# A node group laid out four neighbouring nodes to a partition, and its normalisation shared three tiles to one between ScalarE and VectorE

**Trace summary.** The page is one execution under the profiler, slowest core; times in us unless marked ns, Lnnn a source line. Parts: engine busy times, 40 slices in busy tenths (PEclk is TensorE's granted clock), DMA queues, the critical chain, the costliest instruction groups (busy, mean ns, idle before and its releaser), DMA issues.

```text
span 1421.4 us, 35160 instructions
## 1 busy us (share of the span) xinstructions
PE 1240.9 (87%) x6715; PEld 835.0 (59%) x6715; DVE 1290.6 (91%) x5278; ACT 779.3 (55%) x2306; POOL 960.2 (68%) x1253
## 2 busy tenths in 40 slices
PE   0649999999999999698898989589999999999995
PEld 0514444444444444466666667368888888888874
DVE  3739999999999999699999999449999999999998
ACT  0014333433344333366666667338777777787876
POOL 3637777777777774567776777567677777776732
PEclk9879999999999999799999999679999999999997
DMA  2272332323333332599999999388988888899872
GB/s 54 39 107 71 81 75 69 82 71 73 76 69 80 75 68 61 150 269 260 261 260 258 269 262 242 94 198 231 231 230 226 227 232 223 223 233 230 227 207 64
DMA packets 430864, 229.70 MB, mean 162 GB/s; under 512 B 57470, under 2 KB 419935, under 8 KB 430816
## 3 DMA queue, kind: packets, MB, share of 16 engines
q1 hardware_dynamic: 257248, 123.06, 35.9%
q10 hardware_dynamic: 154752, 76.82, 18.6%
q0 software_dynamic: 18816, 29.33, 9.3%
HBM read 147.63 MB, written 81.46 MB: 161 GB/s over the span
## 4 chain that ended last, share of the span: by engine, by line


## 5 line engine op out<-in xcount | busy, mean ns | idle before, releaser
L1249 PE MATMUL bank<-basis_sb,xg_t 128*128 128x512 f32 x784 | 382.7, 610 | 27.3 <-DVE msgs L939 25.7
L1451 ACT ACTIVATE seeds<-bank,coef 128x128 f32<-128x128 f32 x588 | 166.9, 366 | 306.8 <-PE bank L1249 273.8
L1476 ACT ACTIVATE marks<-marks,shift,rstd 128x128 f32<-128x128 f32 x588 | 256.6, 487 | 28.5 <-DVE shift L1193 23.9
L761 POOL DMA_INDIRECT edge_rows<-edge_now,place_now x196 | 202.9, 1035 | 92.1 <-issue 46.7
L675 POOL DMA_INDIRECT xg<-in_x,src_now x196 | 203.5, 1039 | 79.5 <-POOL src_now L670 39.8
L781 POOL DMA_INDIRECT xg<-x_rows,xg x196 | 210.5, 1074 | 62.2 <-issue 47.7
L1249 PEld LDWEIGHTS bank<-basis_sb,xg_t 128*128 128x128 f32 x784 | 138.2, 191 | 165.8 <-issue 82.8
L939 DVE SCALAR_TENSOR_TENSOR msgs<-bank,coef,msgs 128x128 f32<-128x128 f32 x784 | 210.7, 335 | 0.7 <-PE bank L1249 0.7
L791 POOL TENSOR_TENSOR seeds<-marks,beta_sb 128x512 f32<-128x512 f32 x98 | 124.7, 1272 | 114.6 <-DVE shift L1193 107.8
L1074 DVE SCALAR_TENSOR_TENSOR marks<-count_up,group_start,marks 128x512 f32<-128x512 f32 x196 | 144.2, 736 | 15.0 <-DMA marks<-msg_rows 10.9
L1421 PEld LDWEIGHTS bank<-self_diag,marks 128*128 128x128 f32 x784 | 127.4, 193 | 46.4 <-issue 46.4
(11 more groups left out here) (171 smaller groups left out, 2447.6 us busy)
## 6 DMA issues: line engine op xcount, KB each, us to landing
marks<-msg_rows SPq DMA_DIRECT2D x392, 66.0 KB
marks<-sum_rows SPq DMA_DIRECT2D x392, 66.0 KB
marks<-in_x ACTq DMA_DIRECT2D x97, 256.0 KB
x_rows<-marks ACTq DMA_DIRECT2D x97, 256.0 KB
marks<-x_rows SPq DMA_DIRECT2D x97, 256.0 KB
out<-marks ACTq DMA_DIRECT2D x97, 256.0 KB
msg_rows<-msgs SPq DMA_DIRECT2D x49, 264.0 KB, 3.4
sum_rows<-xg SPq DMA_DIRECT2D x49, 264.0 KB, 3.8
```

What stands on the lines that cost most here:

```text
L761: pool.indirect_dma_start(out=edge_rows, out_offset=bass.IndirectOffsetOnAxis(ap=place_now[:, s, j:j + 1], axis=0), in_=edge_now[:, s, j, ...
L1249: pe.matmul((second_half[w] if half else first_half[j])[:, :], xg_t[:, u % 2, j * P:(j + 1) * P], basis_sb[:, 4 * half:4 * half + 4, :], s ...
L1451: ins = act.activation(seeds[:, j, b, :], first_half[j][:, b * D:(b + 1) * D], ACT.Copy, scale=coef[:, u, j, b:b + 1])
L1476: ins = act.activation(res[:, u % 2, j, :], y[:, ys, j, :], ACT.Identity, scale=rstd[:, m, 0, j:j + 1], bias=shift[:, m, 0, j:j + 1])
```

**Starting point.**

- time, median of 3 runs: 1425.68 us (1422.95 to 1425.94)
- the profiled execution: 1423.25 us, span 1421.4 us
- busy over the span: PE 1240.9 us (87%), DVE 1290.6 us (91%), ACT 779.3 us (55%), POOL 960.2 us (68%)
- granted TensorE clock, mean: 0.964 of full speed
- DMA packets: 430864, 229.70 MB; under 512 B 57470, under 2 KB 419935

**Computes.**

```python
def _L0_gnn_ref(h, src, dst, etype, norm, weight, w_comp, loop_weight, h_bias):
    W_rel = jnp.einsum('rb,bdf->rdf', w_comp, weight)
    agg = jax.ops.segment_sum(h[src] * norm, etype * n_nodes + dst, num_segments=n_rels * n_nodes)
    node_repr = jnp.einsum('rnd,rdf->nf', agg.reshape(n_rels, n_nodes, d_in), W_rel)
    return jax.nn.relu(node_repr + h_bias + h @ loop_weight)

def _L1_gnn_ref(x, edge_index, edge_attr, We, be, W1, b1, W2, b2, eps, gamma, beta):
    i, j = (edge_index[0], edge_index[1])
    msg = x[j] + (edge_attr @ We + be)
    h = (1.0 + eps) * x + jax.ops.segment_sum(msg, i, num_segments=x.shape[0])
    out = jax.nn.relu(h @ W1 + b1) @ W2 + b2
    mu = jnp.mean(out, axis=-1, keepdims=True)
    var = jnp.var(out, axis=-1, keepdims=True)
    return (out - mu) * jax.lax.rsqrt(var + 1e-05) * gamma + beta

edge_index = jnp.stack([src, dst])
x = _layernorm(x + _L0_gnn_ref(x, src, dst, edge_type_32, edge_weight1, ...))
x = _layernorm(x + _L1_gnn_ref(x, edge_index, edge_attr_32, ...))
```

**Modification.** A group's rows now lie with nodes 4p to 4p + 3 on partition p, in loads, stores and the short last group alike. A piece of a transfer is then four rows, 2048 bytes. The one-hot matrices and the message windows stay in tiles of 128 consecutive nodes; the two orders meet in the matmuls, where a new view (nodes_of) takes every fourth column: as the output of the turns of x and of the product with self_diag, both in PSUM, and as the stationary operand act_t, in SBUF, of the turn back and of the product with w2. The products with self_diag now all come ahead of those with the windows. In the middle stage ACT normalises three tiles of a group and DVE one.

```diff
--- before.py
+++ after.py
@@ -56,8 +56,8 @@
     NG = -(-N // GP)
     NT = NG * T
     LAST = (NG - 1) * GP
-    LAST_T = (N - LAST) // P
-    LAST_R = N - LAST - LAST_T * P
+    LAST_P = (N - LAST) // T
+    assert LAST_P * T == N - LAST
     EG = -(-E // GP)
     ET = EG * T
     EROWS = (ET + 1) * P
@@ -65,7 +65,7 @@
     REST = E - FULL * P
     NONE = 1 << 16
     AHEAD = 3
-    ACT_TILES = 2
+    ACT_TILES = 3
     LN_EPS = 1e-5
     MC = D + 4
     DCOL = D
@@ -410,7 +410,7 @@
 
         def rows_count(k, u, before=0):
 
-            return before + 16 * (k + 1) + 16 * last(k, u)
+            return before + 16 * (k + 1)
 
         def groups_of(u):
 
@@ -418,7 +418,7 @@
 
         def nodes2(u):
 
-            return 16 * groups_of(u) + 16 * (u == (NG - 1) % U)
+            return 16 * groups_of(u)
 
         def stored_before(k, u, before=0):
 
@@ -426,15 +426,17 @@
 
         def stored2(s):
 
-            return 16 * (NG // 2 + s)
+            return 16 * len(range(s, NG, 2))
 
         def rows_and_tiles(dram, tiles, k, u):
 
             if last(k, u):
-                mid = LAST + LAST_T * P
-                return [(tiles_of(dram[LAST:mid, :]), tiles[:, 0:LAST_T, :]),
-                        (dram[mid:N, :], tiles[0:LAST_R, LAST_T, :])]
-            return [(tiles_of(dram[bass.ds(node0(k, u), GP), :]), tiles)]
+                return [(fours_of(dram[LAST:N, :]), tiles[0:LAST_P, :, :])]
+            return [(fours_of(dram[bass.ds(node0(k, u), GP), :]), tiles)]
+
+        def nodes_of(cols, j):
+
+            return cols.rearrange("f (p j) -> f p j", j=T)[:, :, j]
 
         def tiles_of(rows):
             return rows.rearrange("(j p) d -> p j d", p=P)
@@ -1344,7 +1346,7 @@
                     pe.wait_ge(nodes_loaded[u], rows_count(k, u))
                     need(pe, lhs2, i - 1)
                     for j in range(T):
-                        ins = pe.transpose(bank[0 + u % 2][:, j * P:(j + 1) * P], xin[:, u, j, :], ident[:, :])
+                        ins = pe.transpose(nodes_of(bank[0 + u % 2][:, :], j), xin[:, u, j, :], ident[:, :])
                     ins.then_inc(turned2, 1)
                 pk, pu, p, ok = node_group(k, u, 1)
                 if ok:
@@ -1366,7 +1368,7 @@
                     need(pe, y2, p - 1)
                     pe.wait_ge(act2, p + 1)
                     for j in range(T):
-                        ins = pe.transpose(bank[4 + s][:, j * P:(j + 1) * P], act_t[:, s, j * P:(j + 1) * P],
+                        ins = pe.transpose(bank[4 + s][:, j * P:(j + 1) * P], nodes_of(act_t[:, s, :], j),
                                            ident[:, :])
                     ins.then_inc(back2, 1)
 
@@ -1399,7 +1401,7 @@
                     pe.matmul(bank[6 + s][:, :], ones_row[0:96, :], b2_rows[0:96, :, :], start=True, stop=False,
                               skip_group_check=True)
                     for j in range(T):
-                        ins = pe.matmul(bank[6 + s][:, j * D:(j + 1) * D], act_t[:, s, j * P:(j + 1) * P],
+                        ins = pe.matmul(bank[6 + s][:, j * D:(j + 1) * D], nodes_of(act_t[:, s, :], j),
                                         w2_sb[:, :], start=False, stop=(j == T - 1), skip_group_check=True)
                     ins.then_inc(o3, 1)
                 pk, pu, p, ok = node_group(k, u, 13)
@@ -1418,10 +1420,11 @@
                     pe.wait_ge(nodes_loaded[pu], rows_count(pk, pu, nodes2(pu)))
                     pe.wait_ge(hot3, p + 1)
                     for j in range(T):
-                        pe.matmul(b[:, j * P:(j + 1) * P], xin[:, pu, j, :], self_diag[:, :],
-                                  start=True, stop=False, skip_group_check=True)
+                        pe.matmul(nodes_of(b[:, :], j), xin[:, pu, j, :], self_diag[:, :],
+                                  start=(j == 0), stop=False, skip_group_check=True)
+                    for j in range(T):
                         ins = pe.matmul(b[:, j * P:(j + 1) * P], mwin[:, pu, j, 0:D], hot[:, pu % 3, j, :],
-                                        start=False, stop=True, skip_group_check=True)
+                                        start=False, stop=(j == T - 1), skip_group_check=True)
                     ins.then_inc(sum3, 1)
                 pk, pu, p, ok = node_group(k, u, 2)
                 if ok:
```

**Effect.**

| | before | changed |
|---|---|---|
| time, median | 1424.97 us (1422.95 to 1425.94) | 1491.43 us (1491.22 to 1491.99) |
| profiled span | 1421.4 us | 1489.4 us |

A forecast was written before the change was run, and what follows sets the result against it. It took DVE (97%), DMA (98%) and PE (90%) as close limits of the middle stage, PE (99.7%) as the third's bound. Saving 11 us over 98 groups gave 1425.7 - 11 = 1414 us, 8 in 10 between 1390 and 1450 us.

The forecast's parts named there:

- The step that failed: Third stage: strided PSUM writes and weight loads cost nothing, and PE keeps its 4.8 us a group.
- The half on PSUM: Third stage: the strided PSUM writes were expected to cost nothing.
- The named danger: Third stage: column stride doubles the eight self_diag passes, up to 152.3 us more, about 1570 us; slower overall had chance 0.32.
- a tenth of it already gives 1430 us: Third stage: a tenth of the possible 152.3 us rise from strided self_diag passes would already give 1430 us.
- this rival: Third stage: strided access slows the self_diag passes, up to about 1570 us; no chance of its own, slower overall 0.32.
- DVE's relief: Middle stage: DVE gives one of two normalised tiles away and drops by about 31 us, 0.31 us of a group.
- ACT would hide part of its issuing behind the longer normalisation: Middle stage: about 0.5 us of ACT's 1.25 us hidden, leaving 2.98 us a group, 0.11 us less.
- DVE delivers its moments earlier: Middle stage: the reason given for ACT's issuing slipping behind the longer normalisation, about 0.5 us hidden.
- The longer DMA pieces: 2048-byte pieces should take load off the DMA engines, 98% busy in the middle stage; no separate time given.

**Why the prediction was wrong.**

**The cause.** The change as a whole measured 66.5 us slower, 1491.4 us. The product with w2 in the third stage reads its stationary operand as every fourth fp32 column, 16 bytes apart. A weight load takes 326 ns instead of 192, the eight of a group 1.94 us instead of 1.08. The third stage was bound by PE (99.7% busy) in all but its last 13 groups, so this lands on the end nearly in full: the stretch from the first to the last of these loads grew from 464.2 to 533.7 us, 67.8 us of it in the first 85 groups. Put into the kernel before as the only edit, the strided read costs 69.7 us (1493.4 us against 1423.7); taken out of the changed kernel, it leaves 1421.4 us. With every second column instead of every fourth, 8 bytes apart, the loads take 196 ns and the kernel 1421.7 us. So the cause is shown both ways, by putting it in and by taking it out.

**The step that failed: "In the third stage I expect the strided PSUM writes and weight loads to cost nothing, and PE keeps its 4.8 us a group."** PE went to 5.6 us a group. The half on PSUM was right. The turns of x in the middle stage and the self_diag products in the third write every fourth column of PSUM, and their matmuls kept 273 and 275 ns. The weight loads, put at nothing, cost 69.7 us as the only edit to the kernel before. No row shown before the change had a strided weight load, so the zero was an assumption and not a reading. The warning sign was in the profile: weight loads of 128 columns follow each other every 0.13 us or so (1.08 us for eight) and just fit behind the matmuls. An operand whose load sits that close behind PE's pace can't double without being seen.

**The named danger was the wrong operand.** The prediction gave strided access as the strongest way to a slower kernel, but priced it on the self_diag matmuls: up to 152 us, to 1570 us. The self_diag matmuls cost nothing more, and the measured loss came from loads that it hadn't priced. The price was too high as well: the 152.3 us of busy time before count stretches that self_diag matmuls shared with the window matmuls between them. Run one after the other, as in the changed kernel, eight of them take 1.05 us, 103 us over 98 groups. The range ended at 1450 us and the time came out at 1491: with "a tenth of it already gives 1430 us" in the text, the upper end left out most of what this rival could cost.

**DVE's relief was worth nothing.** The prediction expected 0.11 us less for a group of the middle stage, 11 us in all. DVE's busy time over 600 to 850 us did fall, from 242.8 to 229.1 us, but that is 0.17 us a group and not the 0.31 us of the prediction, and from the first to the last turn of x the stage took 309.5 us after 310.0. The third tile alone, in the kernel before, made the time 1426.4 us against 1423.7. The reading that ACT would hide part of its issuing behind the longer normalisation was right and its size was off. ACT's groups over 600 to 850 us show it, before:

```profile
L1476 ACT ACTIVATE marks<-marks,shift,rstd 128x128 f32<-128x128 f32 x157 | 68.5, 489 | 0.0
...
L1499 ACT ACTIVATE lhs_t<-bank 128x512 f32<-128x512 f32 x78 | 46.6, 597 | 78.9 <-PE bank L1359 32.2 <-DVE marks L1100 23.7 <-PE bank L1347 15.2
```

and changed:

```profile
L1479 ACT ACTIVATE marks<-marks,shift,rstd 128x128 f32<-128x128 f32 x236 | 98.8, 488 | 0.7 <-DMA x_rows<-marks 0.7
...
L1502 ACT ACTIVATE lhs_t<-bank 128x512 f32<-128x512 f32 x78 | 46.6, 597 | 52.5 <-PE bank L1361 42.3 <-issue 4.6 <-PE bank L1349 4.5
```

The tile adds (98.8 - 68.5) / 79 = 0.38 us to a group. ACT's only idle time of size, ahead of lhs_t, shrinks from 78.9 / 78 = 1.01 us to 52.5 / 78 = 0.67 us: 0.34 us went where the prediction took 0.5. The two nearly cancel: over these 250 us a group takes 3.19 us from one lhs_t to the next in both kernels (the 3.09 us of the prediction was a single, short one). Not all of the 0.34 us is overlap. With the third tile alone, in the old layout, the idle time was 55.4 / 78 = 0.71 us, so 0.30 us are overlap; in the new layout the issue of a load also takes 0.34 us instead of 0.39, and that of a store 0.36 us instead of 0.40.

The reason that the prediction gave, that DVE delivers its moments earlier, fits the traces. In both kernels the issue of the load starts 0.33 us (the median of 79) after the end of DVE's moments, the mean and variance of a group (mv). But ACT then ends its own part later, and DVE's reciprocal waits for ACT's square root in 36 of some 79 groups, 12.6 us in all, where it was 12 groups and 3.9 us before (waits over 600 to 850 us, before and then changed: us in total, times, longest):

```profile
DVE rstd L1092 <- ACT sd L1519: 3.9, 12, 0.4
```

```profile
DVE rstd L1094 <- ACT sd L1522: 12.6, 36, 0.6
```

So part of what DVE was relieved of came back as a wait for the engine that took the tile. What fills the 0.67 us that are left can be read from the timeline of the changed kernel's ACT queue:

```profile
744.99 0.29 ACT L1522 ACTIVATE sd<-mv,ln_eps 128x4 f32<-128x4 f32 x1
745.28 0.36 ACTq L1497 DMA_DIRECT2D x_rows<-marks  x1
745.74 0.60 ACT L1502 ACTIVATE lhs_t<-bank 128x512 f32<-128x512 f32 x1 [0.46 <-PE bank L1361]
746.24 0.68 ACT L1508 ACTIVATE act_t<-bank,h_bias_sb 128x512 f32<-128x512 f32 x1
746.80 1.25 ACT L1479 ACTIVATE marks<-marks,shift,rstd 128x128 f32<-128x128 f32 x3
747.94 0.34 ACTq L449 DMA_DIRECT2D marks<-in_x  x1
747.96 0.29 ACT L1522 ACTIVATE sd<-mv,ln_eps 128x4 f32<-128x4 f32 x1
748.52 0.36 ACTq L1497 DMA_DIRECT2D x_rows<-marks  x1
748.98 0.60 ACT L1502 ACTIVATE lhs_t<-bank 128x512 f32<-128x512 f32 x1 [0.73 <-PE bank L1361]
```

The row names PE as what ended the wait, yet lhs_t follows the start of the store's issue by 0.46 us both times, and by 0.47 us in the median of 78 groups, so it is the issuing that stands ahead of it. That ACT with its issuing binds the middle stage after the change is argued from this timeline, not shown. With the loads of x moved from ACT's queue to SP's, in the changed kernel with w2's operand read contiguously, the time rose from 1421.4 to 1429.9 us, and PE then waited 28.0 us over 600 to 850 us for those loads.

**The longer DMA pieces gained next to nothing.** The prediction expected them to take load off the DMA engines, and they did. Packets fell from 430864 to 280791 and the DMA share of the middle stage from 0.98 to 0.92. With the strided weight load out of the way and the tiles shared two to two as before, the rest of the new layout measured 0.9983 of the kernel before (0.9967 to 0.9999), 2 to 3 us. A DMA share of 0.98 did not mean that the DMA engines alone set the pace.

**What to carry to other kernels.**

When a layout change moves a stride into a matmul, price each operand by itself, and first the stationary one of the stage that PE binds: an fp32 weight load that reads one float of every 16 bytes took 1.7 times as long here, and one that reads one float of every 8 bytes took within 4 ns of a contiguous one. In a stage where DVE and the DMA engines stand at 0.97 and 0.98, PE at 0.90, and ACT's idle time is mostly the issuing of DMAs, work taken from DVE bought nothing here and work taken from the DMA engines 0.17%. Before taking the donor's saving as a gain, add up the row of the engine that receives the work, with the idle time that is really issuing, and ask whether the donor waits for the receiver.

**What the runs showed of the hardware.**

- fp32 weight loads of 128 columns: 192 ns contiguous, 196 ns at a stride of 8 bytes, 326 ns at 16 bytes. In a run of eight, one follows the other after about (1.94 - 0.33) / 7 = 0.23 us at 16 bytes.
- The turn back in the middle stage also loads act_t at 16 bytes. Its loads went from 141 to 206 ns, but each turn of a tile has one load, where the product with w2 has two. Four took 0.56 us instead of 0.47 us, their matmuls went from 273 to 282 ns, and the stage did not get longer (309.5 us after 310.0).
- Matmuls that write fp32 to every fourth column of PSUM kept their time, 275 ns as before. The Trainium skill, "Advanced Engine Details and Errata", "PSUM Cachelines", says that any non-contiguous pattern slows matmuls down significantly; for fp32 outputs of 128 columns the trace does not agree, and the measurement decides.
